# One-hots of the counting sort built further ahead, partly on ScalarE, in a graph, mixer and mixture-of-experts layer

### Which function is being tuned?

```python
def _L0_gnn_ref(x, weight, edge_val, edge_row, edge_col):
    support = x @ weight
    msgs = support[edge_col] * edge_val[:, None]
    out = jax.ops.segment_sum(msgs, edge_row, num_segments=N_NODES)
    return jax.nn.relu(out)

xn = _layernorm(x, axis=-1)
x = x + _L0_gnn_ref(xn, L0_gnn_weight, edge_weight, src, dst) + _L0_mix_ref(xn[None], ...)[0]
x = x + _L0_ffn_ref(_layernorm(x, axis=-1)[None], L0_ffn_router_w, L0_ffn_w1, L0_ffn_w2, L0_ffn_w3)[0]
```

### What was edited?

Units are dealt 16 slots ahead of their group's first slot instead of 6, so group 1's lie in slots 20 to 58 and group 2's in 74 to 134, with group 2's rank steps 10 slots earlier. Mixer beats start at slot 40, not 20, and are spread anew. The two comparisons of a unit are one operation on interleaved places and tiles (4 x room x 2 numbers are compared). VectorE multiplies all four fields in one operation for units 0 to 32; for the later 65 it multiplies fields 0 and 1 only (two operations), and ScalarE scales fields 2 and 3, eight operations of 128 numbers a unit. PE takes a unit up three slots after it was dealt, not one. The ring still holds two units. The first clear of the accumulator goes from GpSimd to ScalarE, a square root is issued within the router's loop, and the last load of expert weights also waits for the end of the edge loop.

```diff
@@ -49,15 +49,16 @@
 SORT_LOADS, UP_TURN = 6, 38
 RANK_STEPS = 7
 FIRST_SLOT = [t // 2 for t in TILES0]
-RANK_AT = [None, [3 * n for n in range(RANK_STEPS)], [FIRST_SLOT[1] - 6 + 2 * n for n in range(RANK_STEPS)]]
-BEATS = ((0, 0), (20, 0), (128, 40), (228, 149))
+LEAD, PE_LAG = 16, 3
+RANK_AT = [None, [3 * n for n in range(RANK_STEPS)], [FIRST_SLOT[1] - LEAD + 2 * n for n in range(RANK_STEPS)]]
+BEATS = ((0, 0), (40, 0), (124, 40), (226, 149))
 
 
 def unit_slots():
 
     slots = {}
     for g in range(1, GROUPS):
-        first, last = RANK_AT[g][-1] + 2, FIRST_SLOT[g] - 6
+        first, last = RANK_AT[g][-1] + 2, FIRST_SLOT[g] - LEAD
         for n in range(UNITS[g]):
             slots[first + n * (last - first) // UNITS[g]] = UNIT0[g] + n
     return slots
@@ -121,16 +122,16 @@
         qk_flat = area(TT * QK)
         qk = qk_flat.rearrange("p (t c) -> p t c", c=QK)
         qT = qk_flat[:, 0:QUADS * P]
-        UW = 2 * WIDE + 2 * P + 8 * P
+        UW = 4 * WIDE + 8 * P
         sort_ring = area(2 * UW)
         pack_a = sort_ring[:, 0:EC].bitcast(i32)
         pack_b = sort_ring[:, EC:2 * EC].bitcast(i32)
         pack_c = sort_ring[:, 2 * EC:3 * EC].bitcast(i32)
         fields = area(2 * EC).bitcast(bf16).rearrange("p (a f s) -> p a f s", f=4, s=2)
         key_b = area(EC // 2).bitcast(bf16)
-        place_b = area(EC // 2).bitcast(bf16)
-        tile_b = area(EC // 2).bitcast(bf16)
+        spots = area(EC).bitcast(bf16).rearrange("p (a i s) -> p a i s", i=2, s=2)
         un_a, un_b, un_c = (area(WIDE).bitcast(i32) for _ in range(3))
+        scale_3 = area(EC - WIDTHS[0] - 2 * 2)
         FOLDS0 = spot[0]
         folds = area(2 * KC * QKV)
         wqkv = folds[:, 0:KC * QKV].rearrange("p (k n) -> p k n", k=KC)
...
@@ -317,12 +321,10 @@
         def unit_views(u, g):
 
             room, base = ROOMS[g], (u % 2) * UW
-            oh_j = sort_ring[:, base:base + 2 * room].bitcast(bf16).rearrange("p (a j s) -> p a j s", a=2, s=2)
-            at = base + 2 * WIDE
-            oh_q = sort_ring[:, at:at + 2 * P].bitcast(bf16).rearrange("p (a q s) -> p a q s", a=2, s=2)
-            at += 2 * P
+            oh = sort_ring[:, base:base + 4 * room].bitcast(bf16).rearrange("p (a i j s) -> p a i j s", a=2, i=2, s=2)
+            at = base + 4 * WIDE
             oh_f = sort_ring[:, at:at + 8 * P].bitcast(bf16).rearrange("p (a f q s) -> p a f q s", a=2, f=4, s=2)
-            return oh_j, oh_q, oh_f
+            return oh, oh[:, :, 1, :, :], oh[:, :, 0, 0:P, :], oh_f
 
         EDGE_BANKS, UP_BANKS, DOWN_BANK, RANK_BANK, FIELD_BANKS = (0, 1), (2, 3), 4, 5, (6, 7)
         block = ctx.enter_context(nc.Block())
@@ -372,6 +374,7 @@
             sp.wait_ge(z2_transposed, 2 * len(CHUNKS) - 1)
             load_up(FOLDS0, WIDE0)
             sp.wait_ge(down_added, 2 * len(CHUNKS) - 1)
+            sp.wait_ge(acc_added, TILES)
             load_up(WIDE0, EXPERTS * KC * W13)
 
             with sp.Fori(0, X_PARTS) as c:
@@ -433,7 +436,6 @@
                                base=HR - 1, pattern=[[HR, 4]], channel_multiplier=-1).then_inc(constants, 1)
 
 
-            pool.memset(acc[:, 0:sup0], 0.0).then_inc(acc_zeroed, 1)
             pool.wait_ge(fold_in, 16 * 6)
             for v in range(2):
                 for k in range(KC):
@@ -593,27 +595,34 @@
                 link(nc.vector.tensor_copy(a, cum[:, 0:T]))
                 link(nc.vector.tensor_scalar(b, a, P - 1, None, ALU.bitwise_and))
                 link(nc.vector.tensor_scalar(c, a, 7, None, ALU.arith_shift_right))
-                link(nc.vector.tensor_copy(place_b[:, at:at + T], b))
-                link(nc.vector.tensor_copy(tile_b[:, at:at + T], c))
+                for i, v in ((0, b), (1, c)):
+                    link(nc.vector.tensor_copy(spots[:, at // 2:(at + T) // 2, i, :],
+                                               v.rearrange("p (a s) -> p a s", s=2)))
                 dve.sem_inc(ranks_done, 1)
 
             def sort_unit(u, g):
 
                 room, a = ROOMS[g], u * 2
-                oh_j, oh_q, oh_f = unit_views(u, g)
-                of_pairs = lambda v, n: v[:, 2 * a:2 * a + 4].rearrange("p (a s) -> p a s", s=2) \
-                    .unsqueeze(2).to_broadcast([P, 2, n, 2])
+                oh, _, oh_q, oh_f = unit_views(u, g)
                 if u >= 2:
                     dve.wait_ge(sort_products, u - 1)
-                link(nc.vector.tensor_tensor(oh_q, iota_2[:, 0:P, :].unsqueeze(1).to_broadcast([P, 2, P, 2]),
-                                             of_pairs(place_b, P), ALU.is_equal))
-                nc.vector.tensor_tensor(oh_j, iota_2[:, 0:room, :].unsqueeze(1).to_broadcast([P, 2, room, 2]),
-                                        of_pairs(tile_b, room), ALU.is_equal).then_inc(sort_onehots, 1)
-                for i in range(2):
-                    nc.vector.tensor_tensor(oh_f[:, i, :, :, :],
-                                            oh_q[:, i, :, :].unsqueeze(1).to_broadcast([P, 4, P, 2]),
-                                            fields[:, a + i, :, :].unsqueeze(2).to_broadcast([P, 4, P, 2]),
-                                            ALU.mult).then_inc(sort_onehots, 1)
+                nc.vector.tensor_tensor(oh.rearrange("p a i j s -> p (a i) j s"),
+                                        iota_2[:, 0:room, :].unsqueeze(1).to_broadcast([P, 4, room, 2]),
+                                        spots[:, a:a + 2, :, :].rearrange("p a i s -> p (a i) s")
+                                        .unsqueeze(2).to_broadcast([P, 4, room, 2]),
+                                        ALU.is_equal).then_inc(spots_compared, 1)
+                dve.wait_ge(spots_compared, u + 1)
+                if u > UNITS[0]:
+                    for i in range(2):
+                        nc.vector.tensor_tensor(oh_f[:, i, 0:2, :, :],
+                                                oh_q[:, i, :, :].unsqueeze(1).to_broadcast([P, 2, P, 2]),
+                                                fields[:, a + i, 0:2, :].unsqueeze(2).to_broadcast([P, 2, P, 2]),
+                                                ALU.mult).then_inc(sort_onehots, 1)
+                else:
+                    nc.vector.tensor_tensor(oh_f[:, :, :, :, :],
+                                            oh_q.unsqueeze(2).to_broadcast([P, 2, 4, P, 2]),
+                                            fields[:, a:a + 2, :, :].unsqueeze(3).to_broadcast([P, 2, 4, P, 2]),
+                                            ALU.mult).then_inc(sort_onehots, 2)
 
             def unpack(g):
 
@@ -720,6 +729,9 @@
 
             dve.wait_ge(table_ready, 1)
             onehots(0)
+            for f, part in ((2, scale_2[:, 0:late_cols]), (3, scale_3)):
+                nc.vector.tensor_copy(part.rearrange("p (a s) -> p a s", s=2), fields[:, WIDTHS[0] // 2 + 2:, f, :]) \
+                    .then_inc(scales_ready, 1)
 
 
             q_v, k_v = qk[:, :, 0:HR], qk[:, :, HR:QK]
@@ -1043,6 +1055,9 @@
                 nc.scalar.activation(root, var, ACT.Sqrt).then_inc(root_ready, 1)
 
 
+            act.wait_ge(constants, 3)
+            nc.scalar.activation(acc[:, 0:sup0], ones[:, 0:1].to_broadcast([P, sup0]), ACT.Copy, scale=0.0) \
+                .then_inc(acc_zeroed, 1)
             act.wait_ge(fold_in, 16 * 6)
             for m in range(KC):
                 act.wait_ge(fold_products, m + 1)
@@ -1173,7 +1188,20 @@
                     nc.scalar.activation(S[:, n, :], hits[:, i % 2, m, :, k], ACT.Copy, scale=tab_w[:, col:col + 1]) \
                         .then_inc(edge_scaled, 1)
 
+            def scale_fields(u, g):
+
+                _, _, oh_q, oh_f = unit_views(u, g)
+                act.wait_ge(spots_compared, u + 1)
+                for a in range(2):
+                    for s in range(2):
+                        col = 4 * (u - UNITS[0] - 1) + 2 * a + s
+                        for f, scales in ((2, scale_2), (3, scale_3)):
+                            ins = nc.scalar.activation(oh_f[:, a, f, :, s], oh_q[:, a, :, s], ACT.Copy,
+                                                       scale=scales[:, col:col + 1])
+                ins.then_inc(fields_scaled, 1)
+
             act.wait_ge(table_ready, 1)
+            act.wait_ge(scales_ready, 2)
             act.wait_ge(edge_onehots, 1)
             for m in range(4):
                 scale_tiles(0, m)
@@ -1185,6 +1213,9 @@
                             if i:
                                 act.wait_ge(edge_products, i * HALF)
                         scale_tiles(i + 1, m)
+                    if UNIT_AT.get(4 * i + m, 0) > UNITS[0]:
+                        u = UNIT_AT[4 * i + m]
+                        scale_fields(u, 1 if u < UNIT0[2] else 2)
                     for _ in beats_at(4 * i + m):
                         advance(mixing)
             finished(mixing)
@@ -1200,6 +1231,8 @@
                     nc.scalar.activation(x1T_ring[:, r % 2, :, 0:n], B[r % 2][:, 0:KC * n]
```

(24 more changed lines are left out.)

### Where does the old version spend its time?

One profiled execution on the slowest core, in us unless ns is written; L12 is line 12 of the kernel. 1 busy time (PEld: TensorE's weight loads), 2 busy tenths in 40 slices (PEclk: granted clock), 3 DMA queues, 4 the chain that ended last, 5 costly groups with the idle time before them and its releaser, 6 DMA issues.

```text
span 1380.0 us, 19055 instructions
## 1 busy us (share of the span) xinstructions
PE 1140.5 (83%) x5833; PEld 863.5 (63%) x5834; DVE 739.2 (54%) x1583; ACT 366.4 (27%) x954; POOL 696.3 (50%) x721
## 2 busy tenths in 40 slices
PE   3896567786557768999999977389999999999994
PEld 2774345575345545766777654357777777777773
DVE  8996589865888876754444436822222222222221
ACT  2531212321121133244344324312212221221120
POOL 5003877776487777537777740123333333333331
PEclk8998669997789999999999998699999999999997
DMA  6004233334123333314443495412221221122123
GB/s 218 1 2 138 75 91 95 94 96 91 34 86 100 96 97 94 77 43 131 133 131 105 141 221 210 177 27 31 34 34 30 34 35 30 30 34 34 30 28 107
DMA packets 52117, 113.64 MB, mean 82 GB/s; under 512 B 10918, under 2 KB 33702, under 8 KB 51366
## 3 DMA queue, kind: packets, MB, share of 16 engines
q0 software_dynamic: 33024, 75.53, 23.0%
q1 hardware_dynamic: 19032, 37.34, 7.7%
HBM read 95.54 MB, written 20.50 MB: 84 GB/s over the span
## 4 chain that ended last, share of the span: by engine, by line
PE 67%; DVE 21%; issue 4%; POOL 4%; DMA 2%; DVEq 1%; POOLq 0%; ACT 0%
PE bank L1585 19%; PE bank L1501 10%; PE bank L1607 10%; PE bank L1293 7%; PE bank L1466 6%; PE bank L1455 5%; DVE W2R L866 4%; DVE R L613 4%; POOL W2R L457 4%; PE bank L1594 3%; DVE R L608 2%; DMA W2R<-support_scratch,shared 2%; DVE R L610 1%; DVE R L579 1%; PE bank L1343 1%
## 5 line engine op out<-in xcount | busy, mean ns | idle before, releaser
L457 POOL DMA_INDIRECT W2R<-support_scratch,shared x464 | 501.9, 1082 | 284.8 <-DVE shared L635 138.7
L866 DVE TENSOR_TENSOR W2R<-bank,W2R 128x256 f32 x464 | 196.0, 422 | 236.6 <-PE bank L1501 202.7
L1501 PE MATMUL bank<-W2R,shared 128*128 128x256 f32 x928 | 268.6, 425 | 63.1 <-DMA W2R<-support_scratch,shared 40.9
L1585 PE MATMUL bank<-R,WM 128*128 x896 | 277.9, 453 | 0.3 <-issue 0.3
L1501 PEld LDWEIGHTS bank<-W2R,shared 128*128 128x128 f32 x928 | 188.6, 212 | 123.9 <-DMA W2R<-support_scratch,shared 49.6
L1173 ACT ACTIVATE shared<-shared 128x128 f32<-128x128 bf16 x464 | 146.6, 389 | 383.9 <-DVE shared L716 378.2
L1585 PEld LDWEIGHTS bank<-R,WM 128*128 128x128 f32 x896 | 166.3, 191 | 71.0 <-issue 2.3
L1293 PE MATMUL bank<-R 128*128 128x152 bf16 (+1 forms) x1568 | 140.2, 245 | 81.0 <-DVE R L613 80.5
L1293 PEld LDWEIGHTS bank<-R 128*128 128x128 bf16 x1568 | 118.4, 103 | 117.1 <-DVE R L613 104.2
L997 DVE TENSOR_TENSOR WM<-WM,bank 128x342 f32<-128x342 f32 x112 | 57.2, 511 | 249.4 <-ACT WM L1237 249.4
L1607 PE MATMUL bank<-W2R,WM 114*128 x672 | 154.4, 379 | 0.8 <-DVE WM L1006 0.8
(11 more groups left out here) (253 smaller groups left out, 985.4 us busy)
## 6 DMA issues: line engine op xcount, KB each, us to landing
W2R<-support_scratch,shared POOLq DMA_INDIRECT x464, 2.8
W2R<-in_w_down SPq DMA_DIRECT2D x1, 5472.0 KB
R<-in_x SPq DMA_DIRECT2D x5, 640.0 KB, 9.3
support_scratch<-W2R SPq DMA_DIRECT2D x1, 3200.0 KB, 10.9
R<-in_w SPq DMA_DIRECT2D x2, 1600.0 KB, 10.4
sum_scratch<-M SPq DMA_DIRECT2D x5, 640.0 KB, 4.5
normalised_scratch<-M SPq DMA_DIRECT2D x1, 3200.0 KB, 15.8
out_rows_dram<-sum_scratch SPq DMA_DIRECT2D x1, 3125.0 KB, 12.0
```

The costliest lines, as they stand in the source:

```text
L457: pool.indirect_dma_start(gathered[:, n, :], None, support_d, bass.IndirectOffsetOnAxis(ap=tab_dst[:, col:col + 1].bitcast(u32), axis=0),) ...
L866: nc.vector.tensor_tensor(part, B[EDGE_BANKS[m % 2]][:, k * C:(k + 1) * C], part, ALU.add) \
L1501: mm(B[EDGE_BANKS[m % 2]][:, k * C:(k + 1) * C], S[:, i % 2 * HALF + 2 * m + k, :], gathered[:, i % RING * HALF + 2 * m + k, :], start=Tru ...
L1585: ins = mm(B[part][:, 0:HH], exT_ring[:, s, k, :], R1[:, ds(e * (KC * W13) + (k * W13 + part * HH), HH)], start=(k == 0), stop=(k == KC - 1))
```

### How fast was the old version?

| | before |
|---|---|
| median of 3 runs (lowest to highest) | 1380.02 us (1376.92 to 1381.82) |
| profiled execution, its own time | 1381.78 us |
| its span, granted clock | 1380.0 us, 0.924 |
| PE / DVE / ACT / POOL busy | 83% / 54% / 27% / 50% |
| first and last gather start | 121.5 and 813.0 us |
| tables unpacked, start of the last operation (L635) | 120.3, 359.9 and 606.4 us |
| PE busy, us of 60, 200:260, 300:360, 360:420, 420:480 | 41.28, 42.01, 33.42, 43.02 |
| PE busy, us of 60, 480:540, 540:600, 600:660, 740:800 | 43.63, 57.36, 59.97, 59.29 |

### What was predicted before the run?

No engine full from 121 to about 540 us, with GpSimd, PE and VectorE holding each other up; then PE paces. Terms -5, -15, -23 and -3 give -46, so 1334 us, 8 times in 10 within 1308 to 1360.

### Did it help?

Faster: a run takes 2.9% less time than it did.

The kernel after the change takes 1340.87 us (median, 1338.26 to 1342.28) against 1380.03 us before: ratio 0.9708, 95% interval 0.9685 to 0.9731, 39 us less.

The account below looks back on a forecast made before the run.

Parts of the forecast that it names:

- the mechanism of the lag: Edge loop: PE taking units up three slots later frees it from 69.4 us of waits for field products.
- Table waits: GpSimd before the tables of groups 1 and 2: most of 44.4 us goes, overlapping with PE's 69.4 us.
- Start of the loop: Before the edge loop: group 0's 33 units save about 0.2 us each, so the loop starts 5 us earlier.
- Slots 0 to 72: First part of the edge loop, which ended at 360 us: 15 us less, beyond the 5 us earlier start.
- ScalarE's load and the ring of two: Slots 20 to 60: ScalarE at about 2.5 us a slot and VectorE waiting for PE, so about 3.05 us each.
- Slots 72 to 124: Middle of the edge loop: 2.85 instead of 3.3 us a slot, 23 us less.
- The rest: The PE-full remainder: unchanged but for a DMA wait near 813 us, 3 us less.
- from 540 us on PE is full: Late edge loop: PE is full and paces the loop at about 2.75 us a slot.
- a shorter DMA wait at the end: Near 813 us: a DMA wait gives 3 us, the only change in the PE-full rest.
- ScalarE's price: ScalarE's eight operations a unit: 0.30 us each, 2.4 us a unit.
- the prediction's strongest case for a slower kernel: ScalarE operations cost 0.39 us; slots 20 to 60 and 74 to 136 take 3.8 us: 1390 us; slower had chance 0.08.
- VectorE's price: VectorE's cost per unit falls from 2.27 to about 1.66 us, 40 us over 65 units.

### Why was the prediction right in its total, and where its terms missed?

**The main cause.** Before the change PE took up a sorting unit one slot after VectorE began it, and so waited 69.4 us for fresh field products, with the edge tiles standing behind. Taking it up three slots later, a change of one number, alone brings the kernel from 1382.05 us (the kernel before in the same comparison) to 1356.46 us, 26 of the 39 us, with VectorE's operations unchanged and PE's wait for them at 0.0 us. Not all of the 69.4 us is gained, as PE then waits longer for gathered rows (42.5 instead of 25.7 us) and for the accumulator (32.2 instead of 16.8 us). The second cause is ScalarE's share of the fields: with all four fields back on VectorE the kernel takes 1357.0 us instead of 1340.87, so it is worth 16 us, and it needs the lag. The new operations with PE again one slot behind and the units 6 slots ahead take 1499.13 us, where the same kernel with three slots takes 1343.94: PE then waits 141.8 us for ScalarE, and over the edge loop it is busy 616 instead of 545 us with the same matmuls, at a mean granted clock of 0.82 instead of 0.91. The parts overlap and can't be summed: lag alone gives 26 us, lead and beats alone 15, both 21.

**Forecast: faster, by 46 us; measured 39 us less, 1340.87 us against 1334 predicted.** The direction held, and so did the mechanism of the lag: PE's waits for field products went. The total is near in part by luck: of its four terms (5 us before the loop, 15 us up to slot 72, 23 us from there to slot 124, 3 us behind it) only the third came near its size, half of that for another reason, and two large misses cancelled.

**Table waits.** The prediction counted on most of the 44.4 us that GpSimd stood before tables, and said that they overlap with PE's 69.4. They went, but no gain from them can be told from the noise: with the units 6 slots ahead, the beats of before and everything else of the change kept, GpSimd waits 30.0 us for tables and the kernel takes 1343.94 us, not clearly more than 1340.87. GpSimd's waits for PE rise from 10.4 to 29.8 us when lead and new beats are put in. They even cost 4.9 us up to slot 154 (596.9 us instead of 592.0) and give 11.9 us from there to the end of the loop (193.0 instead of 204.9 us), where no table is waited for. The lead and the beats were never changed one without the other, so what each does alone stays open.

**Start of the loop, predicted 5 us earlier: it came 1.6 us later** (first gather at 121.5 and 123.1 us). VectorE's busy time on group 0's units did fall, from 13.4 + 15.2 + 41.1 us to 25.2 + 39.2 us, by 5.3 us. But the joined product hands PE all sixteen matmuls of a unit at its end: VectorE's waits for PE in the ring of two went from 2.7 to 6.9 us and PE's for VectorE from 11.2 to 15.5 us (that the joined product is the cause is argued from the code, not run). That makes 4.2 us on VectorE's side; the other 2.7 us between a gain of 5.3 and a start 1.6 us later stay open.

**Slots 0 to 72, predicted 20 us ahead at slot 72: 8.4 us behind.** Slots 20 to 60 took 115.8 us, less than the 122 us that 3.05 us a slot allowed, so ScalarE's load and the ring of two cost less than feared. What the prediction left out is slots 60 to 72: 60.0 us instead of 45.5. The lead puts the second rank there, and the late beats put the mixer's 100 small matmuls into the same slots. For the rank this is in the main a move: slots 72 to 84, where it lay before, took 33.5 us instead of 46.4, and at slot 84 the kernel after is 4.5 us ahead. This is the chain of waits of the kernel after, start us, length us:

```profile
319.76 7.16 DVE R L534
...
328.03 0.62 PE bank L1301 x2
328.65 0.43 PE bank L1302 x2
329.08 5.99 PE bank L1426 x28
335.06 1.88 PE bank L1535 x4
```

PE stood for VectorE's scan of 7.16 us (which before the change ran at 362.6 us, just behind slot 72), and then 28 mixer matmuls took 5.99 us, while 28 of them took 3.09 us before the change (two rows of the kernel before read 3.09 us at 279.96 and 301.55 us). All 100 kept PE busy 16.4 us instead of 11.8, and that much is loss and not a move. The stretches of both kernels (columns: stretch and its length, busy us and counts of PE, PEld, DVE, ACT and POOL, granted clock, DMA share, GB/s):

```profile
310.00:325.00 15.00, 5.49 (x31) 3.93 (x31) 12.36 (x18) 4.15 (x15) 12.56 (x9) 0.77 0.24 70
325.00:340.00 15.00, 10.57 (x40) 9.35 (x40) 6.77 (x21) 2.44 (x8) 11.95 (x11) 0.55 0.40 73
340.00:355.00 15.00, 14.99 (x76) 13.38 (x77) 7.77 (x25) 1.21 (x5) 10.34 (x9) 0.68 0.52 77
```

```profile
260.00:300.00 40.00, 31.12 (x244) 26.59 (x241) 29.44 (x62) 8.24 (x27) 31.03 (x30) 0.93 0.33 96
```

The first fence is the kernel after, the second the kernel before where the same matmuls ran. PE had been busy 5.49 of 15 us before the stretch in which the granted clock was 0.55 of full speed, nearly its lower level of 1.2 GHz, and the matmuls ran in that; before, PE was busy 31 of 40 us and the clock was 0.93.

**Slots 72 to 124, predicted 23 us less: 26.8 us less** (140.7 instead of 167.6 us), at 2.71 us a slot rather than the 2.85 allowed (and 3.22 before rather than the 3.3 assumed). Near in size, but 12.9 us of it lie in slots 72 to 84, out of which the rank steps were moved, and that the prediction didn't count. Slots 84 to 124, where group 2's units lie in both kernels, took 107.3 instead of 121.2 us, 13.9 us less; with the lag as the only change they took 108.7 us.

**The rest, predicted 3 us less: 24.5 us less.** The step that failed is that from 540 us on PE is full and so nothing changes. PE is nearly full there in both kernels, but the change deals it other work. Slots 124 to 154 took 86.1 instead of 95.5 us (the kernel before first):

```profile
529.20:624.80 95.60, 91.17 (x490) 66.73 (x489) 62.19 (x132) 34.70 (x90) 51.06 (x49) 1.00 0.29 73
510.80:596.90 86.10, 85.65 (x434) 66.04 (x432) 48.40 (x104) 48.50 (x140) 59.73 (x60) 1.00 0.39 98
```

5.5 us of the 9.5 are busy time that is gone from this stretch, since group 2's units end at slot 134 instead of 144; the other 4.0 us are PE's waits for field products, which the kernel before still had there. Slots 154 to 226 took 185.1 instead of 190.0 us, with PE busy 184.3 instead of 187.0 us: all four kernels with lead and new beats took 185.1 us, whatever their operations and lag, and the four with the old beats 189.0 to 190.6 us, so the gain there is the new schedule's. Slot 226 to the end of the loop took 7.9 instead of 18.1 us. With the new beats and the old operations it took 10.5 and 10.6 us, with the old beats and the new operations 14.3 and 14.6 us, so most of this too is the schedule's: the last mixer beat lies in slot 225 instead of 227. The 2.5 to 4 us that remain come with the later weight load and the other small changes, of which none was run by itself. The last gather lands no sooner in the kernel after (15.5 us after its issue, 14.65 before), so the few us that the prediction hoped for from a shorter DMA wait at the end aren't seen there.

**ScalarE's price, predicted 0.30 us an operation: 0.29 us.** The start-to-start time, not the record's 0.42 us, was the right figure to use, and the prediction's strongest case for a slower kernel (0.39 us each, 1390 us) fell with it. The Trainium skill, page "VectorE: DVE Perf Modes", section "The TRN2 errata — SBUF-src ops pay a fixed extra latency per instruction", charges a ScalarE operation 224 cycles beside one for each element at 1.2 GHz; for 128 elements that is an estimate of 293 ns, and the trace agrees with 0.29 us between starts. By that row the fixed part is most of it. In this trace eight operations of 128 numbers cost ScalarE 2.4 us where they save VectorE 0.38 us (1.225 us for all four fields in one joined operation, 0.85 us for two of them in two).

**VectorE's price, predicted 0.83 + 2 x 0.415 us a unit: 0.79 to 0.82 + 2 x 0.42 us.** Right. The joined product of 2048 numbers took 1.225 us against 2 x 0.684. The Trainium skill, page "VectorE: DVE Perf Modes", section "Side-by-side: where the cycles go for N=2048 bf16", gives about 1224 ns for such an operation at two elements a cycle, and the trace agrees.

### What carries over to other kernels?

Where a consumer takes up a product right after its makers in a program of fixed slots, put slots between them before anything is made cheaper; here that was one number and two thirds of the gain, and the offload to a slower engine paid only behind it. An offload lengthens the path from operand to product even while it unloads the busy engine (eight operations of 2.4 us in all, for 0.38 us saved on VectorE here), so it is worth its slack or it is a loss: with three slots ScalarE's share took 16 us off, and with one slot the kernel that has it took 117 us more than the kernel before. When a wait vanishes from a feeder with a full ring, look for it under another name before counting it. When work is moved between slots, compare at a slot where both kernels have it behind them: read at slot 72 the change here lost 8.4 us, read at slot 84 it had gained 4.5.

### What did the runs show that was not expected?

Lag and lead together, with the old operations, are not better than the lag alone: 1361.18 us (ratio 0.9811 to 0.9862) against 1356.46 us (0.9787 to 0.9834). They are 17 us behind it at slot 154 (616.6 and 599.7 us) and make up two thirds of that in the rest of the loop. And a stretch in which PE is nearly full still became 9.5 us shorter, in the main because the schedule dealt it less work there. The gathers themselves came at a very even price: 0.95 us each (median) and 0.30 us of issue between them in every kernel, 1.25 us a tile at best, and 1.3 to 1.35 us on average.
